# VectorE takes the low part of v before it normalises the attention

## What was changed

In VectorE's step the wait for the normalised values' input and the three operations of `normalise` move behind the two subtractions that make `v_lo`. Nothing else differs, and the operations are the same.

```diff
                 if st.first(LIN):
                     add_mask(1)
                     add_mask(2)
-                if st.on(WPV):
-                    normalise(st)
                 if st.on(WQK):
                     dve.wait_ge(ev["vhi"], st.this(WQK))
                     buf = st.image(WQK) % 2
...
                                               v1_psum[part].rearrange("p (w h d) -> p w h d", w=2, h=PAIRS),
                                               v_hi[part, buf, :, half, :, 0:2 * HD], ALU.subtract)
                     r.then_inc(ev["vlo"], 1)
+                if st.on(WPV):
+                    normalise(st)
                 if st.first(WQK):
                     window_bias_lo(dve, 1, VECTOR)
                 if st.on(CV2) and not st.tail():
```

## What the kernel has to compute

```python
x = x + _L0_conv_ref(_gn(x), ...)    # linear attention
x = x + _L1_conv_ref(_gn(x), ...)    # windowed attention
x = x + _L2_conv_ref(_gn(x), ...)    # grouped 3x3 convolution, bias, relu
x = x + _L3_conv_ref(_gn(x), ...)    # grouped 3x3 convolution

# in _L1_conv_ref
q, k, v = (qkv[:, :, 0] * SCALE, qkv[:, :, 1], qkv[:, :, 2])
attn = jnp.einsum('wihd,wjhd->whij', q, k)
attn = attn.reshape(n, NW, N_HEAD, WS, WS) + bias[None, None] + MASK[None, :, None]
attn = jax.nn.softmax(attn, axis=-1).reshape(n * NW, N_HEAD, WS, WS)
out = jnp.einsum('whij,wjhd->wihd', attn, v).reshape(n * NW, WS, c)
```

## The kernel as it stood

| what | before |
|---|---|
| time, median of 3 runs (lowest to highest) | 320.74 us (318.23 to 324.92) |
| profiled execution: its time, and the span of its core | 321.12 us, 319.3 us |
| TensorE matmuls busy | 257.3 us (81%) |
| VectorE busy | 185.8 us (58%) |
| ScalarE busy | 161.5 us (51%) |
| GpSimd busy | 104.7 us (33%) |
| chain that ended last, by engine | TensorE 39%, DMA 22%, VectorE 16%, issue 7%, SyncE's queue 7%, ScalarE 4%, GpSimd 2% |

### One profiled run, no edit

One profiled execution on the slowest core, in us unless ns is written; L12 is line 12 of the kernel. 1 busy time (PEld: TensorE's weight loads), 2 busy tenths in 40 slices (PEclk: granted clock), 3 DMA queues, 4 the chain that ended last, 5 costly groups with the idle time before them and its releaser, 6 DMA issues.

```text
span 319.3 us, 9101 instructions
## 1 busy us (share of the span) xinstructions
PE 257.3 (81%) x3561; PEld 184.9 (58%) x3561; DVE 185.8 (58%) x528; ACT 161.5 (51%) x377; POOL 104.7 (33%) x67
## 2 busy tenths in 40 slices
PE   0547487779799989989998979998988967878873
PEld 0435265666667666757685857585857545545431
DVE  4163462748576657666665656575656653437675
ACT  2444247364757554646555546555554530522573
POOL 2972204250607260606050506051515150411120
PEclk9999999999999999999999999999999995879599
DMA  5841516455877877887777677877776865650021
GB/s 148 221 182 41 123 37 125 92 111 119 187 166 183 159 165 159 191 180 192 174 177 160 166 164 179 177 181 147 191 166 162 174 168 120 144 141 18 22 64 49
DMA packets 55166, 45.70 MB, mean 143 GB/s; under 512 B 21844, under 2 KB 48340, under 8 KB 54996
## 3 DMA queue, kind: packets, MB, share of 16 engines
q1 hardware_dynamic: 55124, 45.12, 60.5%
HBM read 33.51 MB, written 11.46 MB: 141 GB/s over the span
## 4 chain that ended last, share of the span: by engine, by line
PE 39%; DMA 22%; DVE 16%; issue 7%; SPq 7%; ACT 4%; POOL 2%; ACTq 0%; DVEq 0%; POOLq 0%
PE bank L431 9%; DMA xn_scratch<-xn 7%; DMA q_spread<-max_t 5%; DMA stack<-xn_scratch 4%; SPq L323 4%; PE bank L508 4%; DVE neg_max L733 4%; DMA q_scratch<-q_split 3%; DMA k_stack<-k_scratch 3%; PE bank L564 2%; POOL rstd L1069 2%; PE bank L526 2%; PE bank L471 2%; PE bank L440 2%; PE bank L566 2%
## 5 line engine op out<-in xcount | busy, mean ns | idle before, releaser
L1069 POOL TENSOR_TENSOR rstd<-var_eps,minus_half 128x4 f32<-128x4 f32 x22 | 23.4, 1066 | 180.2 <-DVE var_eps L699 180.2
L1075 POOL TENSOR_TENSOR p_lo<-p,p_hi 128x1024 f16<-128x1024 f32 x30 | 63.3, 2129 | 24.1 <-DVE xn L708 24.1
L431 PE MATMUL bank<-stack,conv_w 128*32 128x256 f32 x768 | 50.4, 398 | 9.4 <-DMA stack<-xn_scratch 3.6
L733 DVE TENSOR_REDUCE neg_max<-bank 128x16 f16<-128x1024 f32 x32 | 39.0, 1220 | 26.8 <-PE bank L461 26.8
L928 ACT ACTIVATE p<-bank 128x1024 f32<-128x1024 f32 x32 | 32.8, 1025 | 21.6 <-PE bank L446 21.6
L458 PE MATMUL bank<-k_stack,q_spread 96*128 96x64 f16 x512 | 34.7, 193 | 3.6 <-DMA k_stack<-k_scratch 3.3
L458 PEld LDWEIGHTS bank<-k_stack,q_spread 96*128 96x128 f16 x512 | 33.2, 98 | 6.5 <-DMA k_stack<-k_scratch 5.8
L431 PEld LDWEIGHTS bank<-stack,conv_w 128*32 128x32 f32 x768 | 22.5, 112 | 24.9 <-DVE stack L754 6.9
L461 PE MATMUL bank<-mirror,bias 128*128 128x64 f16 x512 | 34.7, 193 | 0.0
L933 ACT ACTIVATE squared<-x_all 128x256 f32<-128x256 f32 x47 | 19.5, 415 | 29.7 <-DVE x_all L856 19.8
L461 PEld LDWEIGHTS bank<-mirror,bias 128*128 128x128 f16 x512 | 33.0, 98 | 1.0
(11 more groups left out here) (102 smaller groups left out, 511.7 us busy)
## 6 DMA issues: line engine op xcount, KB each, us to landing
stack<-xn_scratch SPq DMA_DIRECT2D x84, 161.0 KB, 3.4
q_spread<-q_scratch SPq DMA_DIRECT2D x48, 256.0 KB, 4.3
xn_scratch<-xn SPq DMA_DIRECT2D x28, 162.0 KB, 3.0
k_stack<-k_scratch SPq DMA_DIRECT2D x48, 64.0 KB, 4.4
q_scratch<-q_split SPq DMA_DIRECT2D x16, 128.0 KB, 4.2
k_scratch<-k_split SPq DMA_DIRECT2D x16, 128.0 KB, 3.9
out_ct<-out_sb SPq DMA_DIRECT2D x14, 128.0 KB, 2.9
x_all<-in_x SPq DMA_DIRECT2D x1, 1024.0 KB, 13.1
```

The lines of the kernel that those rows point to most:

```text
L431: mm = pe.matmul(dst[QC * g:QC * (g + 1)], weights[:, dy, g, :], stack[:, g, dy:dy + SIDE, 0:SIDE], start=(dy == 0), stop=(dy == TAP - 1))
L733: dve.tensor_reduce(neg_max[:, cut], s_b[c][:].rearrange("p (a j) -> p a j", j=WS), AX_X, ALU.max, negate=True).then_inc(ev[f"max{c}"], 1)
L1069: pool.tensor_tensor(rstd[:, batch % 2], var_eps[:], minus_half[:], ALU.pow).then_inc(batch_ev["rstd"], 1)
L1075: pool.tensor_tensor(p_lo[:, wx, :], p[:, wx, :], p_hi[:, wx, :], ALU.subtract).then_inc(ev[f"plo{wx}"], 1)
```

## Forecast, written ahead of the run

It took the chain through VectorE's low part of v and TensorE's projection to bound five steps: 5 x 0.55 = 2.75 us, less 0.3 us for DMA waits, gave 320.7 + 2.45 = 323.2 us, range 319.8 to 326.6 us.

## Measured

The kernel now needs 1.8% more time.

The changed kernel took 323.33 us (median of 4 runs, 321.14 to 324.40) against 319.49 us for the kernel before on the same chips (4 runs, 316.16 to 324.92). The ratio is 1.0185, with a 95% interval of 1.012 to 1.0251: slower, by 3.8 to 8.0 us of 319.5; whether by more than 2% stays open. Ratios here compare fast runs alone, while the medians take in slower ones, so a ratio need not be that of the two medians. The prediction's 323.2 us lies close to the measured median, but the median of before was lower here than the 320.74 us it started from, so the loss is larger than the 2.45 us it forecast.

A forecast was written before the change was run, and what follows sets the result against it.

The forecast's parts named there:

- the delay of one step: VectorE idles until ScalarE has rounded v, then takes the low part and normalises: ending about 0.55 us later.
- the early steps: Steps at 61.65, 76.70, 91.91 and 107.15 us, where the chain runs through low part and projection: 0.55 us each.
- one more at 154.60 us: Fifth step with the chain through low part and projection; its 0.55 us delay counts in full.
- 1.1 us of slack: At 169.49 us TensorE starts a convolution, projecting at 171.41 us; the low part ended at 170.26 us, so delay is swallowed.
- other steps: none: Steps outside the five, where something else comes last before the projection: slack swallows the delay, so no loss.

## Review

### Why the prediction was right on a step's delay and short in its sum

**Main cause.** VectorE now stands idle in every step until ScalarE has rounded v: 0.44 us, 11 times from 70 to 250 us. A step, from one projection to the next, that neither a transfer nor the clock holds up takes 15.83 us where it took 15.22. With only the wait for the rounded v put ahead of the normalisation and the order left as it was, the kernel took 324.13 us against 319.69 us, and such a step 15.76 us. With the changed order kept but v handed over in halves, so that the idle time is gone, it took 321.39 us against 319.69 us, and such a step 15.42 us. So the idle time makes 0.4 to 0.5 of the 0.61 us; the rest goes with the new order, and its path is not shown. The Trainium skill, "DVE: scalar operands, raw-bit mode, write accounting and state across instructions", section "Flops that outlive an instruction", says that VectorE's queue is one in-order queue. The trace agrees: VectorE was free at 173.38 us and TensorE had finished the attention's values at 172.0 us, yet the normalisation went behind the low part, at 174.71 us.

**Right: the delay of one step.** The prediction put it at 0.55 us, from VectorE waiting from about 153.0 to 153.5 us while the attention's values lay ready. Measured between projections it is 0.61 us (15.83 - 15.22).

**Right for the early steps.** It said that the delay counts in full where the projection is on the chain that ended last, in four early steps and in one more at 154.60 us. In an execution that kept the full clock (the change with TensorE's gap ahead of the first projection filled) the first projection starts 0.83 and 0.58 us later than in the two executions of the kernel before. The next four steps take 63.44 us against the 61.58 us of the one that kept the clock too: about 0.6 us more in each of the first three, 0.07 us in the fourth. That is 2.4 to 2.7 us in all, where the prediction had 4 x 0.55 = 2.2 us.

**Wrong: that 1.1 us of slack swallows the delay in the other steps.** In the profiled pair the sum seems to bear it out, as the eight steps behind the early ones take 126.64 us after and 126.95 us before. But it isn't the slack of one step that does it. Eight steps of 15.22 us would take 121.8 us; what the old order takes beyond that goes with TensorE's waits for transfers, and these vary. In three executions with the old order in these steps the waits came to 6.5, 6.5 and 2.8 us, and the eight steps took 126.95, 127.03 and 124.39 us. The new order is pinned to its own pace, 8 x 15.83 = 126.64 us, with 0.4 us of such waits left. So the delay of 4.9 us was given back in full against two of these executions, and 2.25 us of it stays against the third. The term "other steps: none" should have been between 0 and 2.25 us.

**Missing: the clock.** In the changed kernel's profiled execution TensorE's granted clock fell to 0.50, the lower of its two levels (1.2 GHz of 2.4), behind a gap of 1.39 us ahead of the first projection, and that step took 17.81 us, 2.0 us over the pace. With the gap filled it took 15.64 us at a clock of 1.00. The Trainium skill, "Advanced Engine Details and Errata", section "Clock Domains", says that the array's clock is gated to 1.2 GHz when idle; the level agrees with the 0.50 here. That this gap brought the fall is not shown: with the changed order in the first step alone the same 1.39 us stood there, and the clock stayed at 1.00 up to 68 us. And the kernel before, run again, shows 0.51 and 0.59 in two such stretches, so these 2.0 us are not shown to be the change's.

**The sum.** Predicted were 2.45 us; the medians differ by 3.84 us, and the interval of the ratio is 3.8 to 8.0 us. Early steps 2.4 to 2.7 us, later steps 0 to 2.25 us and the first step's clock 0 to 2.0 us make 2.4 to 7.0 us. The stretch behind the thirteenth projection varies as well: it took 67.3 us in the changed kernel, and 68.5 and 66.6 us in the two executions of the kernel before, though the prediction counted no delay there and left out that the chain runs through the low part once more, at 266.64 us. In the profiled pair the spans differ by 3.3 us: 0.8 us up to the first projection, 4.0 us in the next four steps with the clock's fall, -0.3 us in the eight behind them and -1.2 us in the rest. How often an execution pays each term can't be read from so few traces and stays open. That 323.2 us came so close to the measured 323.33 us is luck: a sum that was too small was added to a time of before, 320.74 us, that was above the later 319.49 us.

### What to carry to other kernels

When two operations of an in-order engine both gate the same consumer, run first the one whose input is ready first; the reverse order cost the time between the two arrivals here (0.44 us) and a little more, in each step that it set the pace of. Whether steps that wait for transfers hide such a delay is read from the pace of the whole stretch, not from the slack of one step: here a compute pace of 15.83 us was as long as the steps with their waits for transfers in two executions, and longer in a third. Handing an input over in halves can remove the idle time that an order leaves, as it did here.

### What was not expected of the hardware

- The same kernel takes its eight later steps in 126.95 us in one execution and in 124.39 us in another, with no half clock in either stretch; between these two executions this moves more (2.6 us) than the change does there against either of them (0.3 us less, 2.25 us more).
- TensorE's clock fell to half in the first steps, between 62 and about 90 us, in five of the eight executions traced, and its idle time ahead of the first projection doesn't tell in which. It was 0.83 us in both executions of the kernel before, and the clock fell in one of them; it was 1.39 us in the changed kernel, where the clock fell right behind it, and with the changed order in the first step alone, where the clock held up to 68 us. The step around such a stretch took up to 2.0 us over the pace, and 2.4 us in one that also waited for a transfer.
- Putting the old order back in the first step alone did not make the changed kernel quicker: 326.84 us against 319.69 us for the kernel before, a ratio of 1.0255, whose interval (1.0164 to 1.0346) overlaps that of the full change. With intervals this wide it is not shown whether the costs of the parts add up to that of the whole.
